# Output projection in seven block products beside the down projection, with its weight sums on GpSimd

## The diff under test

The output projection takes the form of the down projection: Wo, scaled, is kept as four quarters (o11, o12, o21, o22: 8 row blocks by 512 columns each), and a group has 7 products of 8 matmuls in the banks oX, oY and oZ. VectorE forms three differences of the transposed input (`o_sum`), in the buffers that the down projection's differences also use; ScalarE captures oX three times; VectorE adds three times. GpSimd makes the five weight sums p1, p2, p5, o21 - o22 and o12 - o11; p5 and the two that follow it wait for the last store of h. The x rows have two buffers in place of four, and are loaded after the stores of the group before. ScalarE writes the SiLU over its input. The scratch for dynamic DMAs is set to 8,192 bytes, and all buffers move down by 8 KB.

```diff
-    nc = bass.Bass("TRN2", target_bir_lowering=False)
+    nc = bass.Bass("TRN2", target_bir_lowering=False, dynamic_dma_scratch_size=8192)
...
-        return nc.alloc_sbuf_tensor_at(name, [128, cols], dt, offset=16512 + int(kb * KB))
+        return nc.alloc_sbuf_tensor_at(name, [128, cols], dt, offset=8320 + int(kb * KB))
...
-    xo = [sb(f"xo{b}", D, F32, 96 + 4 * b) for b in range(4)]
+    xo = [sb("xo0", D, F32, 108), sb("xo1", D, F32, 112)]
...
-    cX, cY, cZ, cW = bank[0], bank[1], bank[2], bank[4:8]
+    cX, cY, cZ = bank[0], bank[1], bank[2]
+    oX, oY, oZ = bank[4], bank[5], bank[6]
...  sync, per group
+                for t in range(2):
+                    ca, cb = ((21, 11), (12, 22))[t]
+                    if t == 1 and g + 2 < NGRP:
+                        sy.wait_ge(sD[6], g + 1)
+                        sy.dma_start(out=hb[g % 2][:, :], in_=h_d[g + 2, :, :]).then_inc(sHb[g % 2], 16)
+                    sy.wait_ge(sOu[ca], g + 1)
+                    sy.wait_ge(sOu[cb], g + 1)
+                    i = 2 * g + t
+                    sy.dma_start(out=out_d[i * 128:(i + 1) * 128, :], in_=xo[t][:, :]).then_inc(sOuD[t], 16)
                 if g + 2 < NGRP:
+                    sy.wait_ge(sW[6], g + 1)
+                    load_ogT(g + 2)
+                if g + 1 < NGRP:
+                    for t in range(2):
+                        sy.wait_ge(sOuD[t], 16 * (g + 1))
+                        load_xo(2 * g + 2 + t)
...  gpsimd, behind the scaling of Wo
+            g.drain()
+            g.tensor_add(out=p1[:, :], in0=o11[:, :], in1=o22[:, :]).then_inc(sPs, 1)
+            g.wait_ge(sV[6], NS)
+            g.tensor_add(out=p2[:, :], in0=o12[:, :], in1=o22[:, :]).then_inc(sPs, 1)
+            g.wait_ge(sHD[1], 32 * 24)
+            g.tensor_add(out=p5[:, :], in0=o11[:, :], in1=o21[:, :])
+            g.drain()
+            g.tensor_sub(out=o21[:, :], in0=o21[:, :], in1=o22[:, :]).then_inc(sPs, 1)
+            g.tensor_sub(out=o12[:, :], in0=o12[:, :], in1=o11[:, :]).then_inc(sPs, 1)
...  tensor
+            def outproj(g, m, ps, first):
+                w = {1: p1, 2: p2, 3: o11, 4: o22, 5: p5, 6: o12, 7: o21}[m]
+                y = ogT[g % 2]
+                for k in range(8):
+                    t0 = k * 256
+                    lhs = {1: m_adc[:, k * 128:(k + 1) * 128], 3: m_e[:, k * 128:(k + 1) * 128], 4: m_ca[:, k * 128:(k + 1) * 128],
+                           2: y[:, t0:t0 + 128], 6: y[:, t0 + 128:t0 + 256],
+                           5: y[:, 2048 + t0:2048 + t0 + 128], 7: y[:, 2048 + t0 + 128:2048 + t0 + 256]}[m]
+                    ins = te.matmul(ps[:, :], lhs, w[:, k * 512:(k + 1) * 512], start=(first and k == 0), stop=(k == 7), skip_group_check=True)
+                ins.then_inc(sW[m], 1)
...
-                down(g, 2, cZ, True, True)
-                if g == 0:
-                    te.wait_ge(sWoS, 16)
-                    te.wait_ge(sMul[11], NS - 1)
-                te.wait_ge(sOT[g % 2], 16 * (g // 2 + 1))
-                outproj(g, 0)
+                down(g, 2, cZ, True)
                 if g == 0:
                     te.wait_ge(sDs, 4)
                 te.wait_ge(sCC[2], g + 1)
-                down(g, 7, cX, False, False)
+                down(g, 7, cX, False)
+                te.wait_ge(sHo, 4 * g + 1)
                 if g == 0:
+                    te.wait_ge(sWoS, 16)
                     te.wait_ge(sMul[11], NS)
                     te.wait_ge(sAU22, NS)
-                outproj(g, 1)
+                else:
+                    te.wait_ge(sTm[11], g)
+                outproj(g, 4, oX, True)
                 te.wait_ge(sCC[3], g + 1)
-                down(g, 5, cX, False, True)
+                down(g, 5, cX, False)
+                te.wait_ge(sHo, 4 * g + 4)
+                if g >= 1:
+                    te.wait_ge(sAW22, g)
+                outproj(g, 3, oY, True)
+                if g == 0:
+                    te.wait_ge(sPs, 1)
+                te.wait_ge(sCW[1], g + 1)
+                outproj(g, 1, oX, False)
+                if g == 0:
+                    te.wait_ge(sPs, 2)
+                else:
+                    te.wait_ge(sAW21, g)
+                outproj(g, 2, oZ, True)
+                if g == 0:
+                    te.wait_ge(sPs, 3)
+                te.wait_ge(sCW[2], g + 1)
+                outproj(g, 7, oX, False)
                 if g == 0:
                     te.wait_ge(sDs, 5)
                 te.wait_ge(sAC[12], g + 1)
-                down(g, 6, cY, False, True)
-                outproj(g, 2)
-                outproj(g, 3)
+                down(g, 6, cY, False)
+                te.wait_ge(sCW[3], g + 1)
+                outproj(g, 5, oX, False)
+                if g == 0:
+                    te.wait_ge(sPs, 4)
+                te.wait_ge(sAW, g + 1)
+                outproj(g, 6, oY, False)
...  vector
+            def o_sum(g, m):
+                ...
+                if m == 0:
+                    v.wait_ge(sOT[g % 2], 16 * (g // 2 + 1))
+                    v.wait_ge(sD[4], g + 1)
+                    ins = v.tensor_sub(out=ca, in0=c, in1=a)
+                elif m == 1:
+                    ins = v.tensor_sub(out=c, in0=c, in1=d)
+                elif m == 2:
+                    v.wait_ge(sD[1], g + 1)
+                    v.drain()
+                    ins = v.tensor_sub(out=adc, in0=a, in1=c)
+                else:
+                    v.drain()
+                    ins = v.tensor_sub(out=e_, in0=b, in1=adc)
+                ins.then_inc(sHo, 1)
...
             for g in range(NGRP):
+                for m in range(4):
+                    o_sum(g, m)
                 add_down(g, 21)
                 add_down(g, 12)
-                tile(g, 0)
                 if g + 1 < NGRP:
                     for m in range(4):
                         h_sum(g + 1, m)
+                add_out(g, 21)
+                tile(g, 21)
+                add_out(g, 12)
+                tile(g, 12)
                 add_down(g, 22)
-                for w in range(1, 4):
-                    tile(g, w)
+                tile(g, 11)
+                add_out(g, 22)
+                tile(g, 22)
```

More of the change, by code:

```diff
@@ L195, in build_nc @@
     s1, s2, s5 = sb("s1", 6144, BF16, 64), sb("s2", 6144, BF16, 139), sb("s5", 6144, BF16, 32)
-    wo_at = [24 + 2 * k for k in range(4)] + [193 + 2 * k for k in range(7)] + [78 + 2 * k for k in range(4)] + [179]
-    wo = [sb(f"wo{k}", D, BF16, wo_at[k]) for k in range(16)]
-    wof = [sb(f"wof{b}", D, F32, 181 + 4 * b) for b in range(2)]
+    o22, o11, o12, o21 = sb("o22", 4096, BF16, 24), sb("o11", 4096, BF16, 78), sb("o12", 4096, BF16, 179), sb("o21", 4096, BF16, 187)
+    p1, p2, p5 = sb("p1", 4096, BF16, 207), sb("p2", 4096, BF16, 52), sb("p5", 4096, BF16, 131)
+    wof = [sb(f"wof{b}", D, F32, 195 + 4 * b) for b in range(2)]
     gnt = sb("gnt", 4, F32, 120)
-    hb = [sb("hb0", 24 * 256, BF16, 181), sb("hb1", 24 * 256, BF16, 44)]
-    h_ca, h_adc, h_e = sb("hca", 12 * 128, BF16, 123), sb("hadc", 12 * 128, BF16, 126), sb("he", 12 * 128, BF16, 151)
-    ogT = [sb("ogT0", 16 * 256, BF16, 56), sb("ogT1", 16 * 256, BF16, 88)]
-    xo = [sb(f"xo{b}", D, F32, 96 + 4 * b) for b in range(4)]
-    capC = {1: sb("capC1", 512, F32, 129), 2: sb("capC2", 512, F32, 76), 3: sb("capC3", 512, F32, 131)}
-    fs = {21: sb("fs21", 512, F32, 133), 12: sb("fs12", 512, F32, 112), 11: sb("fs11", 512, F32, 114), 22: sb("fs22", 512, F32, 116)}
-    t1 = [sb(f"t1{b}", 512, F32, 118 + 2 * b) for b in range(2)]
+    hb = [sb("hb0", 24 * 256, BF16, 195), sb("hb1", 24 * 256, BF16, 88)]
+    ogT = [sb("ogT0", 16 * 256, BF16, 44), sb("ogT1", 16 * 256, BF16, 100)]
+    m_ca, m_adc, m_e = sb("mca", 12 * 128, BF16, 123), sb("madc", 12 * 128, BF16, 126), sb("me", 12 * 128, BF16, 151)
+    xo = [sb("xo0", D, F32, 108), sb("xo1", D, F32, 112)]
+    capC = {1: sb("capC1", 512, F32, 129), 2: sb("capC2", 512, F32, 76), 3: sb("capC3", 512, F32, 60)}
+    capW = {1: sb("capW1", 512, F32, 116), 2: sb("capW2", 512, F32, 118), 3: sb("capW3", 512, F32, 86)}
+    fs11 = sb("fs11", 512, F32, 62)
     bank = [nc.alloc_psum_tensor(f"bank{i}", [128, 512], F32) for i in range(8)]
@@ L251, in build_nc @@
     sOT = [sem(f"sOT{b}") for b in range(2)]
-    sXo = [sem(f"sXo{b}") for b in range(4)]
+    sXo = [sem(f"sXo{b}") for b in range(2)]
     sD = {m: sem(f"sDown{m}") for m in range(1, 8)}
@@ L256, in build_nc @@
     sF = {c: sem(f"sF{c}") for c in (11, 12, 21, 22)}
-    sWo, sTm, sOu = sem("sWo"), sem("sTm"), sem("sOu")
-    sOuD = [sem(f"sOuD{b}") for b in range(4)]
+    sHo = sem("sHo")
+    sPs = sem("sPs")
+    sW = {m: sem(f"sOutp{m}") for m in range(1, 8)}
+    sCW = {m: sem(f"sCapW{m}") for m in (1, 2, 3)}
+    sAW = sem("sAddW12")
+    sAW21, sAW22 = sem("sAddW21"), sem("sAddW22")
+    sTm = {c: sem(f"sTm{c}") for c in (11, 12, 21, 22)}
+    sOu = {c: sem(f"sOu{c}") for c in (11, 12, 21, 22)}
+    sOuD = [sem(f"sOuD{b}") for b in range(2)]
     NC_A = 4 * NU
```

(95 more changed lines are left out.)

## The computation

```python
xn = layernorm(x)                        # over 1024
q, k = rotary(xn @ Wq), rotary(xn @ Wk)  # 4 heads of 256
v, g = xn @ Wv, silu(xn @ Wg)            # 4 heads of 512
o = chunk_retention(q, k, v, gamma)      # recurrent, causal
s = (rmsnorm(o, gn_weight) * g) @ Wo     # 2048 -> 1024
h = silu(xn @ w_gate.T / 127) * (xn @ w_up.T / 127)   # 1024 -> 3072
f = h @ w_down.T / 127                   # 3072 -> 1024
out = x + s * silu(f)
```

## Where the time went without the edit

| | |
|---|---|
| time, median of 3 runs | 1991.45 us (1987.84 to 1993.01) |
| the profiled execution's own time | 1988.67 us |
| its span in the profile (slowest core) | 1986.4 us |
| spans of the eight cores | 1974.7 to 1986.4 us |
| TensorE busy | 1921.2 us, 97% |
| VectorE, ScalarE, GpSimd busy | 959.7, 830.8, 163.0 us |
| chain that ended last | PE 90%, DMA 3%, others 2% or less each |
| output projection (L691) | 1024 matmuls |
| down projection (L683) | 14% + 11% of the chain with L691 |

### Its profile

One profiled execution on the slowest core, in us unless ns is written; L12 is line 12 of the kernel. 1 busy time (PEld: TensorE's weight loads), 2 busy tenths in 40 slices (PEclk: granted clock), 3 DMA queues, 4 the chain that ended last, 5 costly groups with the idle time before them and its releaser, 6 DMA issues.

```text
span 1986.4 us, 29067 instructions; the slowest of 8 cores (1974.7 to 1986.4 us)
## 1 busy us (share of the span) xinstructions
PE 1921.2 (97%) x9024; PEld 872.5 (44%) x9024; DVE 959.7 (48%) x1700; ACT 830.8 (42%) x1510; POOL 163.0 (8%) x212
## 2 busy tenths in 40 slices
PE   4799999999999999989999999999999999999999
PEld 2344444444444444434444444444444444444444
DVE  4444444333333334457766666666674333332423
ACT  3466666555555555554444444444431111111111
POOL 0011111111211111120000000121000000000000
PEclk9899999999999999999999999999999999999999
DMA  7764321332311112123543346774456463646451
GB/s 180 162 146 119 91 63 45 58 70 49 69 33 33 33 33 54 33 70 75 117 86 85 85 88 122 164 179 128 107 141 188 138 178 110 189 119 168 138 148 43
DMA packets 224980, 205.45 MB, mean 103 GB/s; under 512 B 135744, under 2 KB 202432, under 8 KB 218560
## 3 DMA queue, kind: packets, MB, share of 16 engines
q1 hardware_dynamic: 215728, 151.16, 27.8%
q0 software_dynamic: 9104, 52.43, 14.3%
HBM read 156.37 MB, written 58.72 MB: 108 GB/s over the span
## 4 chain that ended last, share of the span: by engine, by line
PE 90%; DMA 3%; SPq 2%; DVE 2%; issue 2%; ACT 1%; POOL 1%; DVEq 0%; ACTq 0%; POOLq 0%
PE bank L540 26%; PE bank L482 21%; PE bank L683 14%; PE bank L691 11%; PE bank L478 11%; PE bank L510 3%; PE bank L523 2%; PE bank L505 1%; SPq L314 1%; DMA xnT<-xn 1%; DMA wv<-wv 1%; PE bank L493 1%; DMA ktok<-qkT 0%; DMA wr<-gu 0%; POOL og L412 0%
## 5 line engine op out<-in xcount | busy, mean ns | idle before, releaser
L482 PE MATMUL bank<-wv,xnT 128*128 128x512 bf16 x1024 | 244.0, 387 | 12.4 <-DMA wv<-wv 6.2
L482 PE MATMUL bank<-wg,xnT 128*128 128x512 bf16 x1024 | 235.5, 379 | 0.0
L691 PE MATMUL bank<-wo,ogT 128*128 128x512 bf16 x1024 | 228.8, 379 | 0.0
L976 DVE TENSOR_TENSOR atm<-bank,dp 128x128 bf16<-128x128 f32 x128 | 37.2, 291 | 377.4 <-PE bank L493 377.2
L540 PE MATMUL bank<-xnT,wr 128*128 128x512 bf16 x768 | 182.8, 381 | 11.8 <-ACT capG L814 11.7
L831 ACT ACTIVATE sgf<-capG 128x512 bf16<-128x512 f32 x144 | 90.8, 631 | 225.2 <-DVE capG L1080 225.2
L540 PE MATMUL bank<-xnT,ws 128*128 128x512 bf16 x768 | 181.6, 379 | 0.0
L882 ACT COPY capC<-bank 128x512 f32<-128x512 f32 x48 | 28.1, 586 | 322.3 <-PE bank L683 322.3
L1183 DVE TENSOR_TENSOR capC<-bank,capC 128x512 f32<-128x512 f32 x48 | 33.1, 691 | 257.0 <-PE bank L683 166.6
L482 PEld LDWEIGHTS bank<-wv,xnT 128*128 128x128 bf16 x1024 | 98.8, 99 | 124.4 <-issue 22.7
L691 PEld LDWEIGHTS bank<-wo,ogT 128*128 128x128 bf16 x1024 | 100.2, 98 | 120.8
(11 more groups left out here) (102 smaller groups left out, 2521.4 us busy)
## 6 DMA issues: line engine op xcount, KB each, us to landing
wr<-gu POOLq DMA_DIRECT2D x24, 1024.0 KB, 8.9
h_d<-hst SPq DMA_DIRECT2D x96, 256.0 KB, 7.8
hb<-h_d SPq DMA_DIRECT2D x16, 1536.0 KB, 7.3
xt<-x SPq DMA_DIRECT2D x32, 512.0 KB, 5.7
og_d<-og SPq DMA_DIRECT2D x32, 512.0 KB, 3.0
xo<-x SPq DMA_DIRECT2D x32, 512.0 KB, 4.3
out<-xo SPq DMA_DIRECT2D x32, 512.0 KB, 3.3
wof<-wo POOLq DMA_DIRECT2D x16, 512.0 KB, 9.5
```

Of the source, the lines that this page charges most:

```text
L482: ins = te.matmul(ps[:, :], xnT[s][:, k * T + t0 + c * 128:k * T + t0 + (c + 1) * 128], w[:, k * 512:(k + 1) * 512], start=(k == 0), stop= ...
L691: ins = te.matmul(cW[w][:, :], ogT[g % 2][:, k * 256 + t * 128:k * 256 + (t + 1) * 128], wo[k][:, n * 512:(n + 1) * 512], start=(k == 0), ...
```

## A guess before measuring

TensorE was taken as the bound, busy all 100.00 us of a steady window. 1991.5 - 27.5 (matmuls) + 12 (first group) + 0.7 (one add behind the last matmul) = 1976.7 us; predicted 1976.5 us, range 1966 to 1985.

## On the chip

New time over old: 1.0087, so slower.

The changed kernel took 2007.37 us (median of 4 runs, 2005.56 to 2009.37) beside 1992.23 us for the kernel before. The ratio is 1.0087, with a 95% interval of 1.0075 to 1.01: slower by about 17 us. In some executions of any of these kernels the cores of one or both dies run at a lower granted clock and take longer (one of the four of before here, several in the experiments): the medians contain them, the ratios and their intervals leave them out.

A forecast was written before the change was run, and what follows sets the result against it.

The forecast's parts named there:

- The saving: Output projection: 1,024 matmuls become 896, all on the path; 128 x 0.215 = 27.5 us go, a group shrinks from 31.8 to 30.1 us.
- The longer chain of captures, adds and differences: Steady groups: ScalarE captures and VectorE adds and differences are ready some microseconds before TensorE asks, so no wait.
- The scratch: Halved scratch for dynamic DMAs: should cost nothing, since loads on that queue were issued far ahead of their use.
- The first group: First group of the output projection's stage: waits for weight sums and differences of ogT, together 12 us.
- a down weight sum: First group: product 7 of the down projection needs a VectorE sum that ends at 1483.4; 2.5 us of waiting.
- the first difference of ogT: First group: the first output product needs differences VectorE begins only after its last weight sum at 1488.8; about 3.5 us.
- GpSimd's sums: First group: 7 us for each 4,096-column sum; products 7 and 6 wait for two and three, about 5 and 1 us.
- a rival that slows GpSimd: First group: VectorE slows GpSimd's two-operand sums, about 15 us each; 1996 us. Slower by over 0.3% had chance 0.04.
- The strongest way to the slower side: First group waits some 31 us for GpSimd sums of about 15 us each; 1996 us. Slower by over 0.3%: chance 0.04.

## Looking back

### Why the prediction was wrong

**The main cause.** A gain of 15 us was forecast. The change made the kernel 17 us slower because it gave five sums of 4,096 columns to GpSimd. While each ran (7.9 to 8.4 us), VectorE instructions with two SBUF operands stood still, and TensorE waited for VectorE. The same five sums put alone into the kernel before, into a buffer that nothing reads, cost 33 us (ratio 1.0165); the change with the sums on VectorE took 1976.73 us, 12.7 us faster than before (ratio 0.9936). The Trainium skill, in "SBUF — State Buffer", section "Who interferes with whom", says that a VectorE instruction with two SBUF inputs contends with a GpSimd instruction that reads SBUF, because its second input comes through a shared read interface, and that one with at most one SBUF input, outside VectorE's 2-port modes, does not. The traces agree: with the sums alone in the kernel before, two VectorE instructions of the same shape ran beside the same sums, and the one with both inputs in SBUF took 7.28 us, the one with an input in PSUM 0.69 us.

**The saving: right.** The 128 matmuls that go were to give 27.5 us, at 0.215 us each. A group went from 31.9 us to 30.2 us, and TensorE has no wait in a steady group, with 465 matmuls in 100 us before and after. The longer chain of captures, adds and differences stays off the path, as predicted, and so do the two x buffers, which the prediction did not mention.

**The scratch: right.** It was to cost nothing, and halving it alone gave a ratio of 1.0007 (0.9996 to 1.0019).

**The first group: wrong, the step that failed.** The prediction gave it 12 us of waiting: 2.5 us for a down weight sum, 3.5 us for the first difference of ogT, 5 and 1 us for GpSimd's sums. It measured 32.4 us of waits: 8.4 us behind a stretched difference of h (8.50 us in place of 0.96), 0.3 us for the down weight sum, 3.5 us for the first difference of ogT, as forecast, and 20.2 us for its last. None was for GpSimd. The prediction counted GpSimd's sums as work beside VectorE, whose price falls due only where someone reads the result. It kept VectorE's times of the trace before, with GpSimd idle, for a stretch in which GpSimd now works. It knew that the two might slow each other, but only as a rival that slows GpSimd; what was slowed was VectorE. Two of four differences of ogT took 8.22 us in place of 0.69, and a third 8.41, so TensorE waited 20.2 us for the last of them. The trace before held the sign in small: where GpSimd scales a row block of Wo, a VectorE product with both inputs in SBUF takes 1.52 us in place of 0.69 and ends 0.5 us after it.

```profile
1408.70 1.12 POOL L443 TENSOR_SCALAR wo<-wof,gnt 128x1024 bf16<-128x1024 f32 x1 [0.34 <-DMA wof<-wo]
1408.84 1.52 DVE L1100 TENSOR_TENSOR hst<-capU,sgf 128x512 bf16<-128x512 f32 x1
```

**The end of the second stage: missed.** The prediction has no term for the first sum, p1, which GpSimd makes in the second stage. Beside it, a VectorE product of the gate and up results (0.69 us otherwise) took 7.58 us at 1433, and TensorE waited 6.9 us. With 3.0 us of half clock behind that wait, the stage ended 9.2 us later.

**The clock: missed.** After its long waits TensorE ran at half clock, 1.2 GHz, for some microseconds. From 1490 to 1494.5 us the granted clock was 0.50, and 12 matmuls took 5.03 us against 2.75. Over the three such places, behind the waits of 6.9, 8.4 and 20.2 us, that is 3.0 + 2.3 + 2.1 = 7.4 us beside the waits.

**The predicted time.** The forecast of 1976.5 us is what the kernel takes with the sums on VectorE (1976.73 us). That is partly luck: there the waits of the first group are 2.6, 1.8, 2.5 and 2.5 us and the half clock adds 3.4 us, 12.8 us in all, near the 12 us that were assumed for other reasons. The estimate of 7 us for a GpSimd sum, from 850 ns for 512 columns with one operand, was 1 us low. The strongest way to the slower side, 1996 us, had the right engine but the wrong mechanism: it wanted GpSimd's sums to take 15 us and TensorE to wait for them; they took 8, and TensorE waited for none of them.

**Cutting the sums is not enough.** With each sum cut into eight pieces of 512 columns the kernel was 12 us faster than the change but still slower than before (ratio 1.0025, 1.0012 to 1.0039). VectorE then waits for about one piece at a time (a difference of ogT takes 1.46 to 1.63 us), but eight pieces beside VectorE's large sums took 20.3 us, and TensorE waited 10.1 us for GpSimd's o21. What a cut with the pieces placed where VectorE is idle would give was not tried.

### What to carry to other kernels

Before moving work from VectorE to GpSimd, list the VectorE instructions with two SBUF operands in that stretch, and charge each up to the full length of the GpSimd instruction that it meets (0.69 us became 8.22 here). Instructions with a PSUM operand went free of this (0.69 us inside a sum). Compare that with leaving the work on VectorE: here a sum takes 2.28 us there, 5 x 2.28 = 11.4 us in all, against 41 us of GpSimd instructions during which VectorE's two-operand instructions stood still. In a trace, a VectorE instruction that is ten times its usual length and ends just after a GpSimd one is the mark of this, and the waits will name VectorE, not GpSimd.

### What the runs showed of the hardware

- The two engines alternate when both have instructions waiting. In the changed kernel, with GpSimd's last three sums back to back, VectorE got one instruction in after each: three differences of ogT, started at 1506.06, 1514.57 and 1522.88 us, took 8.2 to 8.4 us each, though each needs 0.69 us alone.
- Being held up works in both directions: with the sums cut into pieces of 512 columns, eight pieces took 20.3 us beside VectorE's sums of 3.35 us, against 8 us for the same columns in one instruction.
- The Trainium skill, in "SBUF — State Buffer", section "SBUF: two separate sides", calls the shared pair an exclusive lock for the whole instruction and no split of bandwidth. The traces agree: a held VectorE instruction ends 0.5 to 0.8 us after GpSimd's, whether it began 0.1 us after it (in the changed kernel) or 1.9 us after it (with the sums alone in the kernel before).
- Within a wait of 20.2 us TensorE's granted clock fell to 0.50 (1.2 GHz), and matmuls ran at half rate before it was 1.00 again; these are the rows of the kernel after for the end of the wait, the first work behind it, and the work after that.

```profile
1518.00:1531.00 13.00, 0.00 (x0) 0.00 (x0) 12.91 (x2) 0.00 (x0) 12.55 (x2) 0.50 0.00 0
1531.20:1535.00 3.80, 3.75 (x9) 1.31 (x10) 2.83 (x4) 2.12 (x4) 0.00 (x0) 0.50 0.00 0
1536.00:1546.00 10.00, 10.00 (x48) 4.51 (x46) 7.60 (x11) 1.80 (x3) 0.00 (x0) 1.00 0.01 2
```
